# Row stage of a graph network: groups of 128 segments, two to a step, in place of groups of 64, four to a step

## What was changed

Each bin's segments are padded to groups of 128 (were 64) and a step takes two groups (were four). A step still holds 256 segments and 48 matmuls of the same shape; its groups now have eight tiles (were four), so TILES goes from 4 to 8 and the one-hots of one matmul lie eight elements apart (were four). A step loads two bin offsets (were four). One row of a stored `z` tile is 384 floats long (was 192), in 128 x 2 pieces (were 128 x 4). The padded table grows from 272 to 296 steps; the attribute jobs stay at 17 for a layer, so 24 steps stand behind the last one.

```diff
-GSEG = 64
-QUAD = 4
+GSEG = 128
+QUAD = 2
 MAX_GROUPS = (NCH * ((B + NI * (SEG - 1)) // SEG) + NI * (GSEG - 1)) // GSEG
 DEEP = 4
 NQ = -(-MAX_GROUPS // (DEEP * QUAD)) * DEEP
...
-ROUND64 = 1.5 * 2 ** 29
+ROUND128 = 1.5 * 2 ** 30
...
-LAYER_JOBS = (NQ // JOB_QUADS, NQ // JOB_QUADS)
+LAYER_JOBS = (17, 17)
...
-        GROUP_AT = [(0, 0), (1, 0), (6, 64)]
-        assert NG <= 2 * BANK + 128
+        GROUP_AT = [(0, 0), (1, 0)]
+        assert BANK < NG <= 2 * BANK
...
                     two_jobs(pairs - 1)
+                    for t in range(JOB_QUADS * LAYER_JOBS[n], NQ):
+                        los(t, t % DEEP, t // DEEP)
...
                     for g in range(QUAD):
                         for a in range(TILES):
-                            c0 = (g % 2) * TILES * D + a * D
+                            c0 = a * D
                             for k in range(PIECES):
-                                last = T.matmul(ps[:, B_GROUP + 2 * (s % 2) + g // 2, c0:c0 + D], one_hot[:, g, a, :],
+                                last = T.matmul(ps[:, B_GROUP + 2 * (s % 2) + g, c0:c0 + D], one_hot[:, g, a, :],
                                                 hs[0:NP, bass.ds(offs[g] + k * D, D)], start=(k == 0), stop=(k == PIECES - 1))
```

More of the change, by code:

```diff
@@ L71 @@
 JOB_QUADS = 16
-LAYER_JOBS = (NQ // JOB_QUADS, NQ // JOB_QUADS)
+LAYER_JOBS = (17, 17)
 JOB_AT = (SORT_JOBS + EARLY, SORT_JOBS + 2 * EARLY + LAYER_JOBS[0])
 assert SORT_JOBS % 2 == 0 and SORT_JOBS + 2 * EARLY + sum(LAYER_JOBS) == NCH
-assert NQ % JOB_QUADS == 0 and JOB_QUADS % DEEP == 0 and LAYER_JOBS[0] % 2 == 1 and JOB_AT[0] % 2 == 0
+assert NQ >= JOB_QUADS * max(LAYER_JOBS) and JOB_QUADS % DEEP == 0 and LAYER_JOBS[0] % 2 == 1 and JOB_AT[0] % 2 == 0
 LATE_FILLS = NCH - SORT_JOBS
@@ L994, in _ @@
             link(V.tensor_tensor_scan(pre, ones_f, segs, 0.0, ALU.add, ALU.add))
-            link(V.tensor_scalar(total[:, 0:1], pre[:, NCH - 1:NCH], GSEG / 2 - 0.5, ROUND64, ALU.add, ALU.add))
-            V.tensor_scalar(total[:, 1:2], total[:, 0:1], ROUND64, None, ALU.subtract).then_inc(total_ready, 1)
+            link(V.tensor_scalar(total[:, 0:1], pre[:, NCH - 1:NCH], GSEG / 2 - 0.5, ROUND128, ALU.add, ALU.add))
+            V.tensor_scalar(total[:, 1:2], total[:, 0:1], ROUND128, None, ALU.subtract).then_inc(total_ready, 1)
             link(V.tensor_tensor(pre, pre, segs, ALU.subtract))
```

## The computation

```python
h = relu(layernorm(x)); x = x + segment_sum(h[src] * edge_weight, dst)                    # layer 0
h = relu(layernorm(x)); x = x + (1 + eps) * h + segment_sum(relu(h[src] + edge_attr), dst) # layer 1
h = relu(layernorm(x)); x = x + relu(segment_sum(edge_weight * (h @ w)[src], dst) + b)     # layer 2
h = relu(layernorm(x)); x = x + relu(segment_sum(h2[src, edge_type] * edge_weight1, dst) + bias2)  # layer 3
# in layer 3, h2[node, relation] = relu(h @ weight1[relation] + bias1) @ weight2[relation]
```

## The kernel as it stood

| what | value |
|---|---|
| time, median of 3 runs | 12906.65 us (12902.86 to 12914.96) |
| the profiled execution's own time | 12947.29 us |
| its span | 12945.3 us |
| TensorE busy, mean granted clock | 55%, 0.685 |
| VectorE, ScalarE, GpSimd busy | 52%, 13%, 67% |
| one-hots L1107 | 816 of 1324 ns |
| matmuls L1364 | 39168, 1826.6 us busy |
| copies L782 | 816 of 801 ns |
| scatters L650 from `ov` | 988 of 1335 ns, 333.0 us idle before them |

### Its profile

One profiled execution on the slowest core, in us unless ns is written; L12 is line 12 of the kernel. 1 busy time (PEld: TensorE's weight loads), 2 busy tenths in 40 slices (PEclk: granted clock), 3 DMA queues, 4 the chain that ended last, 5 costly groups with the idle time before them and its releaser, 6 DMA issues.

```text
span 12945.3 us, 236102 instructions
## 1 busy us (share of the span) xinstructions
PE 7113.9 (55%) x82225; PEld 6808.7 (53%) x82226; DVE 6741.6 (52%) x7051; ACT 1639.0 (13%) x4432; POOL 8648.9 (67%) x8470
## 2 busy tenths in 40 slices
PE   3445445480047799777997779994222222222223
PEld 3444444480047799677887779994222222222223
DVE  8999999931034588644897448872111111111111
ACT  0000000000012233222222223321000000000000
POOL 5777777777788766787663005635777777777776
PEclk7666666655555699655997559997565566555655
DMA  4222212110058744588775774441111111111111
GB/s 106 88 83 88 66 61 64 61 63 13 1 170 260 224 124 124 174 260 247 230 232 178 232 231 133 123 112 49 20 20 19 20 19 20 20 19 20 19 20 25
DMA packets 1027599, 1306.67 MB, mean 101 GB/s; under 512 B 244302, under 2 KB 829392, under 8 KB 1025007
## 3 DMA queue, kind: packets, MB, share of 16 engines
q1 hardware_dynamic: 261352, 530.65, 13.7%
q0 software_dynamic: 317440, 452.07, 13.3%
q10 hardware_dynamic: 448704, 322.58, 8.4%
HBM read 877.54 MB, written 524.56 MB: 108 GB/s over the span
## 4 chain that ended last, share of the span: by engine, by line
POOL 44%; PE 27%; issue 20%; DVE 6%; DVEq 1%; SPq 1%; ACT 0%; DMA 0%; POOLq 0%; ACTq 0%
POOL ov L720 23%; POOL sorted_attr L650 17%; PE ps L1364 14%; PE ps L1407 11%; POOL zlo L673 4%; DVE ov L1181 3%; DVE ov L1175 1%; PE ps L1484 1%; PE ps L1471 1%; SPq L449 0%; ACT ov L782 0%; PE ps L1448 0%; PE ps L1450 0%; DVE ov L1177 0%; DVEq L1137 0%
## 5 line engine op out<-in xcount | busy, mean ns | idle before, releaser
L720 POOL DMA_INDIRECT ov<-table,idx x3224 | 3085.3, 957 | 1217.5 <-issue 981.8
L1420 PE MATMUL ps<-ov 128*48 128x112 f32 x6448 | 1161.0, 373 | 2919.2 <-DVE ov L1214 2919.2
L650 POOL DMA_INDIRECT sorted_attr<-h x2236 | 2197.3, 983 | 725.9 <-issue 681.1
L1420 PEld LDWEIGHTS ps<-ov 128*48 128x48 f32 x6448 | 1098.5, 191 | 2981.5 <-issue 2981.5
L703 POOL DMA_INDIRECT ov<-z,idxb x1488 | 1522.6, 1023 | 1711.3 <-issue 1189.7
L1364 PE MATMUL ps<-big,ov 125*128 x39168 | 1826.6, 212 | 1370.8 <-DVE ov L1107 801.8
L1364 PEld LDWEIGHTS ps<-big,ov 125*128 125x128 bf16 x39168 | 1700.7, 118 | 1496.7 <-issue 1469.8
L1407 PE MATMUL ps<-ov 128*48 128x112 f32 x23808 | 2342.8, 260 | 122.4 <-DVE ov L1181 122.4
L1407 PEld LDWEIGHTS ps<-ov 128*48 128x48 f32 x23808 | 2277.1, 123 | 187.8 <-ACT ov L812 85.0
L1107 DVE TENSOR_SCALAR ov<-ov,pidx 125x2048 bf16<-125x2048 uint8 x816 | 1080.3, 1324 | 1888.3 <-PE ps L1364 1211.9
L1312 PE MATMUL ps<-ov,big 128*128 128x96 f32 x6448 | 1070.2, 347 | 1268.4 <-DVE ov L972 652.4
(11 more groups left out here) (165 smaller groups left out, 4916.7 us busy)
## 6 DMA issues: line engine op xcount, KB each, us to landing
z<-ov ACTq DMA_DIRECT2D x816, 384.0 KB
ov<-zlo SPq DMA_DIRECT2D x816, 256.0 KB
sorted_attr<-nought SPq DMA_DIRECT2D x124, 768.0 KB
ov<-sorted_attr SPq DMA_DIRECT2D x496, 192.0 KB, 3.2
h<-in_edge_attr_dram SPq DMA_DIRECT2D x86, 624.0 KB
ov<-table,idx POOLq DMA_INDIRECT x3224, 2.3
sorted_attr<-h POOLq DMA_INDIRECT x2236
ov<-z,idxb POOLq DMA_INDIRECT x1488
```

The lines of the kernel that those rows point to most:

```text
L650: E_.indirect_dma_start(sorted_attr, bass.IndirectOffsetOnAxis(where[:, q, c:c + 1], 0), of[:, q, c, :], None).then_inc(attr_put[q], 16)
L720: E_.indirect_dma_start(gath[:, b, q, c, :], None, table3, bass.IndirectOffsetOnAxis(idx3[:, b, q * H + c:q * H + c + 1], 0)).then_inc(gat ...
L1420: last = T.matmul(ps[0:D, B_AGG + b, 0:W], gath[:, b, q, c, :], hot3[:, q, c, :], start=(q == 0 and c == 0), stop=(q == 1 and c == H - 1))
```

## On the chip

Change in run time: +5.8%.

| | median of fast runs | ratio to the kernel before (95% interval) |
|---|---|---|
| before | 12904.76 us | |
| after | 13650.87 us (13648.88 to 13654.08) | 1.0578 (1.0559 to 1.0596) |

What follows compares the result with a forecast made beforehand. The prediction took TensorE's instruction stream to bound the row stages. With the added steps counted in, -50 us in the third stage and about -20 us in each of the first two summed to -90 us: 12820 us, range 12700 to 13030.

Steps and rivals of the forecast that it cites:

- strongest way to the other side: Row stages: register work hides behind matmuls, steps stay near 2.8 us, 72 steps cost 202 us, 13110 us; slower by over 0.2%: 0.28.
- the work of a step: Row stages: the work of one step, with its 48 matmuls in a burst of about 2.2 us, stays.
- The 24 steps in each of three stages: Three row stages: 72 added steps at the old pace of 2.8 us, 202 us, all on the path.
- The register work that was to be won: Hole between bursts: two offset loads and six register operations fewer, 0.35 us of 2.8 in the third stage, -50 us there.
- The limit of the first two stages: First two row stages: GpSimd's scatters, 730 us, hold steps at 2.6 to 2.7 us, so about -20 us each.

## Looking back

### Why the prediction was wrong

The forecast was 12820 us, 0.7% faster; the measured time is 13651 us, 5.8% slower and outside the range. Its "strongest way to the other side", 13110 us, was too low as well.

1. **The main cause: each weight load became slower, and the forecast held the work of a step for unchanged.** It counted 48 matmuls of the same shape and did not look at how their weights lie. With groups of 128 the one-hots of a tile lie eight bf16 elements (16 bytes) apart in SBUF, where they lay four (8 bytes) apart. The median weight load rose from 117 to 171 ns and the burst of 48 matmuls from 2.28 to 3.23 us. In the kernel before, interleaving two groups so that this distance went from 8 to 16 bytes gave 171 ns too and 388 us more. In the changed kernel, putting it back to 8 bytes gave 117 ns and 13176 us, 475 us less, and packing the weights to 2 bytes gave the same time (118 ns in the third stage, 13181 us). The burst alone would have cost more, 0.95 us in each of 888 steps; part of it was taken back because the slower bursts hide more of the hole behind them (point 4).

   The Trainium skill, "SBUF — State Buffer", section "Specifications (TRN2)", says that SBUF has lines of 16 bytes and that accesses need at least two hits in a line for full bandwidth. At the 1.2 GHz level the runs agree with that: at 8 bytes, two weights to a line, the load is as fast as packed, and at 16 bytes it is slow. At the 2.4 GHz level they agree only in part: a load took 118 ns at 8 bytes and 96 ns packed. No run here tried another distance or moved the weights against the lines, so that the line is the reason is not shown.

2. **The 24 steps in each of three stages: right.** They were put at 2.8 us each, 202 us. With the weights 8 bytes apart, 296 instead of 272 steps cost 208 us.

3. **The register work that was to be won: wrong, sign included.** The forecast took two offset loads and six register operations out of each step and put that at 0.35 us. It also set the third stage's new time against 780 us, where the stage took 768 us from first to last matmul. With the weights 8 bytes apart and 272 steps, exactly this part of the change was left (with longer pieces in the stores), and the kernel took 12968 us, 0.40% more than before (interval 0.26 to 0.54%). The first error was in reading the code: the profile has one load instruction in a step, whatever number of offsets it brings. It took a median of 746 ns for four and 944 ns for two. The second was to count the register operations that stand among the matmuls: with six of them instead of 12 the burst stayed at 2.27 to 2.28 us, so nothing was won there. It is the load that makes the hole: in the kernel before the next burst began 0.16 us (median) after a load ended, and with one load of 16 offsets for four steps, all 12 register operations kept, three of four holes closed. That was still no way to shorten them. The fourth hole grew to 2.7 us and more, TensorE was idle for 199 us in the third stage instead of 158, and the 97 us that this kernel won came out of TensorE's busy time: the granted clock was 0.80 instead of 0.56, and one long burst stood in place of four. What each of the two gave was not measured apart.

4. **The smaller hole after the change was no gain.** The chain shows 0.22 us where it showed 0.40 to 0.66. With packed weights the hole is 0.5 to 0.6 us again. The load of the offsets starts while matmuls are still queued, and the slower these are, the more of the load is hidden. With 16 bytes between weights and four offsets, TensorE was idle for 26 us of the third stage, where it had been for 158.

5. **The limit of the first two stages did not bear on the change, but it is there.** GpSimd's scatters were seen as the next limit, which holds a step at 2.6 to 2.7 us and 272 steps at 730 us. The changed kernel's steps took 3.5 us there, and 94 scatters ran in 200 us where 121 had. With one load of offsets for four steps TensorE was fast enough to meet it: the two stages took 744 and 747 us, and the chain of waits ran over the scatters for 80% of the first, where it had run over TensorE.

6. **The granted clock is at most a small part of the loss.** It fell from 0.56 to 0.50 in the third stage, but with packed weights it stood at 0.50 too, at 2.88 us a step.

From kernel to kernel the differences are: weights back from 16 to 8 bytes 475 us, 72 steps 208 us, the rest of the change 51 us. They add up to 734 us, and the 12 us to the 746 are the difference between the kernel before's two medians (12904.76 and 12916.93 us), taken at different times.

### What to carry to other kernels

When a tile factor changes, look at what it does to the innermost step of the operand that TensorE loads as weights, not only at the count and shape of the matmuls: here a step of 16 bytes instead of 8 cost 20 ns on a matmul of 48 columns. If another engine writes that operand anyway, it can write it packed; VectorE did so at the same 1287 ns, and at the higher clock level packed weights were faster than 8 bytes apart as well. Before a hole is put down to a number of small instructions, find the one long instruction in it, and ask whether it is shorter or only better hidden. And when holes close, add up the idle time before the gain is put down to them: here it had grown.

### What the runs showed of the hardware

- A register load on TensorE's queue is slow and not in proportion to what it brings: median 944 ns for two values, 746 for four, 2518 for sixteen. Why two take longer than four is open. The Trainium skill, "DMA: Bandwidth & Descriptors", section "Latency and other measured facts", gives about 600 ns as a floor of such a load. Here the shortest one of four values took 330 ns, and the measurement decides.
- The length of a weight load depends on the distance of the weights and on the clock level: 171 ns at 16 bytes (1.2 GHz), 117 to 118 ns at 8 bytes at either level, and packed 118 ns at 1.2 GHz but 96 ns at 2.4 GHz.
- TensorE shown as 94% busy stood at a granted clock of 0.50 (1.2 GHz) throughout the third row stage. In the kernel before, with bursts of 48 matmuls, the granted clock was 0.56 there. With one offset load for four steps, when bursts of over 100 matmuls ran at a stretch with holes of 2.7 us and more between them, it was 0.80, a mix of both levels:

```profile
7100.00:7400.00 300.00, 213.61 (x5445) 209.87 (x5446) 146.00 (x114) 91.70 (x114) 0.00 (x0) 0.80 0.80 250
```
